# Local attention in windows of 64 keys back: row sums from a column of ones, division of the outputs, normalisation on GpSimd, half of the exponentials in one instruction, scores from 64-row operands in two banks

## The diff under test

In the stage `window`:

- V gets a column of ones for each head (65 columns). The product with V now takes the transposed exponentials as the stationary operand (128 x 128) and streams the 65 columns of V, so its output is tokens x (64 features, sum). The sum over the exponentials on VectorE is gone; VectorE divides the outputs (reciprocal and multiplication, for 4 heads at a time), TensorE transposes them (4 transposes), and ScalarE copies them as before. The multiplication of the exponentials on GpSimd is gone.
- q and k are both multiplied by their inverse norms on GpSimd, before the transposes; the sum of the two rotary terms stays on GpSimd, in halves of 256.
- The two rotary terms come from one VectorE instruction over 1024 elements per q or k (three before), with the table of the second permuted on the host; the sum of the squares is one reduction over 1024 (two before), and the floor of 1e-24 is a maximum with a second column.
- Keys are no longer kept with zeros: even heads are scored on rows 0 to 63 and odd heads on rows 64 to 127 of the array, the two into different banks, one matmul of 128 columns per head.
- Odd heads take 4 exponentials of 128 from PSUM as before. For even heads VectorE subtracts the maximum into SBUF (128 x 512), and one exponential of 512 works in place.
- The token shift is done by TensorE (a product with a shift matrix for the second half of the features), with one copy in place of two; the tile with the shifted input is double. The output products run a step later, and the pipeline drains in 8 steps rather than 7.

In the diff "..." stands for removed lines (they stand in the listing of the kernel before) and for declarations left out.

```diff
--- before.py
+++ after.py
@@ -2156,10 +2156,12 @@
 INNER = WH * WD
 HALF = WD // 2
 PAIRS = WH // 2
...
+DRAIN = 8
+HEAD_COLS = WD + 1
+X_AT = 4 * HEAD_COLS
+
+
+def phase_window(chain, block, name, x_in, x_out, wqkv_in, wo_in, tables_in, q_scale_in, k_scale_in, ident_in, shift_in, mask_in, consts_in):
@@ -2172,47 +2174,45 @@
         sb, ps, sem = ph.sb, ph.ps, ph.sem
         wqkv, wo = sb("wqkv", [D, 3 * INNER]), sb("wo", [128, PAIRS, D])
         ident, identb, maskb = sb("ident", [128, 128]), sb("identb", [128, 128], BF16), sb("maskb", [S, S], BF16)
...
+        shift, maskf, consts = sb("shift", [S, S]), sb("maskf", [S, S]), sb("consts", [128, 4])
+        tables, scales = sb("tables", [S, 4, WD]), sb("scales", [S, 4, WD])
         x, xr, R = ([sb(f"{n}{u}", [S, GB, D]) for u in range(2)] for n in ("x", "xr", "R"))
...
+        xs = [sb(f"xs{i}", [D, S]) for i in range(2)]
+        sq, ss, floor = sb("sq", [S, 2 * WH, WD]), sb("ss", [S, 2 * WH, 2]), sb("floor", [S, 2 * WH])
         rn = [sb(f"rn{i}", [S, 2 * WH]) for i in range(2)]
...
+        AB = [sb(f"AB{j}", [S, 2, WH, WD]) for j in range(2)]
         rot = [[sb(f"rot{j}{i}", [S, WH, WD]) for i in range(2)] for j in range(2)]
...
+        V = [sb(f"V{b}", [S, WH, HEAD_COLS]) for b in range(GB)]
+        qT, kT = sb("qT", [128, PAIRS, S]), sb("kT", [128, PAIRS, S])
+        neg_max = sb("neg_max", [S, 2, PAIRS])
+        P, PT = [sb(f"P{i}", [S, 2, PAIRS, S]) for i in range(2)], sb("PT", [S, 2, PAIRS, S])
+        rec, on = sb("rec", [S, 2, PAIRS]), sb("on", [S, PAIRS, 2, WD])
+        oT = [sb(f"oT{i}", [128, PAIRS, S]) for i in range(2)]
+        pQ, pK, pV, pO = (ps(n, [S, 512]) for n in ("pQ", "pK", "pV", "pO"))
         pT = [ps(f"pT{i}", [128, 4, S]) for i in range(2)]
...
+        pS = [ps(f"pS{j}", [S, PAIRS, S]) for j in range(2)]
+        outs = [p[:, 0:PAIRS * HEAD_COLS].rearrange("p (c d) -> p c d", d=HEAD_COLS) for p in (pO, pV)]
+        pX = pO[:, X_AT:X_AT + S]
...
         h0, h1 = slice(0, HALF), slice(HALF, WD)
...
+        pairs = [(wqkv[:, :], wqkv_in), (ident[:, :], ident_in), (shift[:, :], shift_in), (tables[:, :, :], tables_in),
+                 (consts[:, :], consts_in), (maskf[:, :], mask_in), (wo[:, :, :], wo_in)]
+        pairs += [(scales[:, row, :], scale_in.partition_broadcast(S))
+                  for row, scale_in in enumerate((q_scale_in, q_scale_in, k_scale_in, k_scale_in))]
...
-        KQ = (1, 0)
+        SET_UP = 7
+        EXPS = PAIRS + 1
         def seq(n):
@@ -2243,29 +2243,30 @@
         @block.gpsimd
         def _(pool):
             ph.enter(pool, "pool")
...
+
+            def normalise(n, i, at, j):
+                pool.wait_ge(rn_done, n + 1)
+                pool.wait_ge(rot_added, n * 4 + 2 * at + 2)
+                nc.gpsimd.tensor_tensor(rot[j][i][:, :, :], rot[j][i][:, :, :],
+                                        rn[i][:, WH * j:WH * j + WH].unsqueeze(2).to_broadcast([S, WH, WD]), ALU.mult).then_inc(normed, 1)
+
+            def add(n, i, at, j):
+                pool.wait_ge(ab_done, n * 2 + at + 1)
+                if seq(n - 2):
+                    pool.wait_ge(t_ready, (n - 2) * 2 + at + 1)
+                for to, fr in ((h0, h1), (h1, h0)):
+                    nc.gpsimd.tensor_tensor(rot[j][i][:, :, to], AB[j][:, 0, :, to], AB[j][:, 1, :, fr], ALU.add).then_inc(rot_added, 1)
+
             for s, g, u, b in seq_steps(pool):
...
+                if seq(s - 2):
+                    normalise(s - 2, b % 2, 0, 1)
+                    normalise(s - 2, b % 2, 1, 0)
                 if seq(s - 1):
...
+                    add(s - 1, (b - 1) % 2, 0, 1)
+                    add(s - 1, (b - 1) % 2, 1, 0)
+                if b == 3 and there(g - 2):
                     pool.wait_ge(summed, (g - 1) * GB)
+                    pool.nop(nofuse=True)
                     pool.dma_start(x_out[g - 2, :, :, :], R[u][:, :, :]).then_inc(stored[u], 16)
             for u in range(2):
                 pool.wait_ge(stored[u], 16 * (NG // 2))
@@ -2275,86 +2276,122 @@
         def _(pe):
             ph.enter(pe, "pe")
             pe.wait_ge(ph.consts_in, all_consts)
-            pe.wait_ge(set_up, 4)
             for s, g, u, b in seq_steps(pe):
...
                 if seq(s - 4):
                     n, i = s - 4, b % 2
...
+                    for j in (1, 0):
+                        pe.wait_ge(exp_done, n * EXPS + (PAIRS if j else EXPS))
+                        if j and seq(s - 3):
+                            pe.wait_ge(t_copied, (s - 3) * 2 + 1)
+                        elif j:
                             pe.wait_ge(pt_copied, n * 2)
...
+                        elif seq(s - 6):
+                            pe.wait_ge(ot_copied, s - 5)
+                        else:
+                            pe.wait_ge(t_copied, (s - 3) * 2 + 2)
+                        for c in range(PAIRS):
+                            last = nc.tensor.transpose(pT[j][:, c, :], P[i][:, j, c, :], ident[:, :])
+                        last.then_inc(pt_ready, 1)
                 if seq(s):
                     if b == 0:
                         pe.wait_ge(loaded[u], (g - u) * 8 + 16)
                     if seq(s - 1):
...
+                        pe.wait_ge(xs_copied, s)
+                    if seq(s - 5):
+                        pe.wait_ge(on_done, (s - 5) * 2 + 1)
+                    nc.tensor.matmul(pX[0:64, :], x[u][:, b, 0:64], ident[:, :], start=True, stop=True)
+                    nc.tensor.matmul(pX[64:128, :], x[u][:, b, 64:128], shift[:, :], start=True, stop=True).then_inc(xt_ready, 1)
+                if seq(s - 1):
+                    n, i = s - 1, (b - 1) % 2
+                    pe.wait_ge(xs_copied, n + 1)
+                    if seq(n - 1):
+                        pe.wait_ge(ab_done, (n - 1) * 2 + 1)
+                    nc.tensor.matmul(pK[:, :], xs[i][:, :], wqkv[:, INNER:2 * INNER], start=True, stop=True).then_inc(k_ready, 1)
+                    if seq(s - 5):
+                        pe.wait_ge(on_done, (s - 5) * 2 + 2)
+                    elif seq(n - 1):
+                        pe.wait_ge(v_copied, n)
+                    nc.tensor.matmul(pV[:, :], xs[i][:, :], wqkv[:, 2 * INNER:3 * INNER], start=True, stop=True).then_inc(v_ready, 1)
+                if seq(s - 2):
+                    n, i = s - 2, b % 2
+                    pe.wait_ge(normed, n * 2 + 1)
+                    if seq(s - 4):
+                        pe.wait_ge(pt_copied, (s - 4) * 2 + 1)
+                    elif seq(n - 1):
+                        pe.wait_ge(t_copied, (n - 1) * 2 + 1)
+                    for c in range(PAIRS):
+                        last = nc.tensor.transpose(pT[1][:, c, :], rot[1][i][:, 2 * c:2 * c + 2, :].rearrange("p h d -> p (h d)"),
+                                                   ident[:, :])
+                    last.then_inc(t_ready, 1)
+                if seq(s - 1):
+                    n, i = s - 1, (b - 1) % 2
+                    if seq(s - 7):
+                        pe.wait_ge(summed, s - 6)
+                    elif seq(n - 1):
+                        pe.wait_ge(ab_done, n * 2)
+                    nc.tensor.matmul(pQ[:, :], xs[i][:, :], wqkv[:, 0:INNER], start=True, stop=True).then_inc(q_ready, 1)
+                if seq(s - 2):
+                    n, i = s - 2, b % 2
+                    pe.wait_ge(normed, n * 2 + 2)
+                    if seq(s - 4):
+                        pe.wait_ge(pt_copied, (s - 4) * 2 + 2)
+                    elif seq(n - 1):
+                        pe.wait_ge(t_copied, (n - 1) * 2 + 2)
+                    for c in range(PAIRS):
+                        last = nc.tensor.transpose(pT[0][:, c, :], rot[0][i][:, 2 * c:2 * c + 2, :].rearrange("p h d -> p (h d)"),
+                                                   ident[:, :])
+                    last.then_inc(t_ready, 1)
+                    if isinstance(n, int) and n == 0:
+                        pe.wait_ge(set_up, SET_UP)
+                    if seq(n - 1):
+                        pe.wait_ge(exp_done, n * EXPS)
+                    for j in range(2):
+                        nc.tensor.matmul(pS[j][:, :, :], identb[:, :], maskb[:, :].unsqueeze(1).to_broadcast([S, PAIRS, S]),
+                                         start=True, stop=False, skip_group_check=True)
                 if seq(s - 4):
                     n = s - 4
...
+                    for at, j in enumerate((1, 0)):
+                        pe.wait_ge(pt_copied, n * 2 + at + 1)
+                        if seq(n - 1):
+                            pe.wait_ge(on_done, (n - 1) * 2 + j + 1)
+                        if j == 0 and seq(s):
+                            pe.wait_ge(xs_copied, s + 1)
+                        if j == 1 and seq(s - 1):
+                            pe.wait_ge(v_copied, s)
+                        for c in range(PAIRS):
```

(162 more changed lines are left out.)

178 lines of the change are left out of this document (5 added, 173 removed).

## What the kernel has to compute

```python
h = shift_token(x)                      # second half of the features comes from the token before
q, k, v = split(h @ wqkv, 3)            # 128 x 512 each: 8 heads of 64
q = l2norm(q) * q_scale                 # t / max(norm(t), 1e-12), for each token and head
k = l2norm(k) * k_scale
q, k = rotary_xpos(q, k)                # q*cos*s + rotate_half(q)*sin*s ; k with 1/s
sim = (8 * q) @ k.T                     # for each head, 128 x 128
sim = where((j > i) | (j < i - 64), -max, sim)
out = softmax(sim) @ v
x = x + out @ wo
```

## Baseline

| what | value |
|---|---|
| median of 3 runs | 3722.03 us (3720.81 to 3723.74) |
| the profiled execution | 3730.87 us, span 3729.1 us, mean granted TensorE clock 0.945 |
| TensorE busy in the span | 3083.3 us (83%) |
| VectorE busy | 2761.7 us (74%) |
| ScalarE busy | 2539.7 us (68%) |
| GpSimd busy | 1309.0 us (35%) |
| the two `window` stages: first and last start of the K product | 2036.2 us, 3516.5 us |
| one steady stretch of 100 us in the first (2400 to 2500 us): busy | TensorE 89.15, VectorE 86.91, ScalarE 84.87, GpSimd 47.76 us |
| in the same stretch | 10 sequences: 10.0 us for one |

### Profiler output for the unedited kernel

The page is one execution under the profiler, slowest core; times in us unless marked ns, Lnnn a source line. Parts: engine busy times, 40 slices in busy tenths (PEclk is TensorE's granted clock), DMA queues, the critical chain, the costliest instruction groups (busy, mean ns, idle before and its releaser), DMA issues. The chain is left out here.

```text
span 3729.1 us, 79673 instructions
## 1 busy us (share of the span) xinstructions
PE 3083.3 (83%) x23892; PEld 2192.5 (59%) x23892; DVE 2761.7 (74%) x7214; ACT 2539.7 (68%) x5664; POOL 1309.0 (35%) x1671
## 2 busy tenths in 40 slices
PE   6759998777997387888886888888898898888888
PEld 3326777456887265666554566666654566666654
DVE  6866666754665766888787888888754888888766
ACT  6647776544665245777675888888754788888855
POOL 0011121574444112333333444444421444444433
PEclk8869998898999698999998999999999999999999
DMA  4123333332222644555422000000011000000021
GB/s 155 59 93 86 90 97 115 97 109 68 61 63 67 203 143 136 178 173 173 130 68 80 12 18 23 20 17 23 28 51 60 10 21 23 17 20 23 31 71 56
DMA packets 170819, 276.48 MB, mean 74 GB/s; under 512 B 26042, under 2 KB 100964, under 8 KB 169956
## 3 DMA queue, kind: packets, MB, share of 16 engines
q1 hardware_dynamic: 133876, 146.54, 13.5%
q0 software_dynamic: 36576, 117.92, 9.4%
q10 hardware_dynamic: 176, 9.58, 0.8%
HBM read 196.43 MB, written 87.11 MB: 76 GB/s over the span
## 5 line engine op out<-in xcount | busy, mean ns | idle before, releaser
L2257 POOL TENSOR_TENSOR window_P<-window_P,window_rec 128x512 f32<-128x512 f32 x256 | 265.7, 1038 | 573.3 <-DVE window_rec L2456 573.3
L2381 ACT ACTIVATE window_P<-window_pS,window_bias,window_rn 128x128 f32<-128x128 f32 x1024 | 371.7, 468 | 5.7 <-DVE window_bias L2489 2.8
L2265 POOL TENSOR_TENSOR window_rot<-window_A,window_B 128x512 f32<-128x512 f32 x256 | 326.0, 1273 | 133.4 <-DVE window_B L2443 133.4
L2318 PE MATMUL window_pS<-window_kTm,window_qT 128*128 128x256 f32 x1024 | 268.5, 385 | 0.0
L2452 DVE TENSOR_REDUCE window_total<-window_P 128x4 f32<-128x512 f32 x256 | 175.5, 686 | 108.8 <-ACT window_P L2381 108.8
L2411 ACT ACTIVATE window_PT<-window_pT 128x512 f32<-128x512 f32 x256 | 139.1, 596 | 171.5 <-PE window_pT L2328 171.5
L1750 DVE SCALAR_TENSOR_TENSOR moe_Hf<-moe_pU,moe_act_g 128x512 f32<-128x512 f32 x208 | 143.4, 689 | 141.0 <-PE moe_pU L1496 86.4
L1607 ACT ACTIVATE moe_act_g<-moe_pG 128x512 f32<-128x512 f32 x208 | 125.8, 605 | 153.0 <-PE moe_pG L1496 107.5
L2318 PEld LDWEIGHTS window_pS<-window_kTm,window_qT 128*128 128x128 f32 x1024 | 199.6, 195 | 36.9 <-issue 1.1
L1428 POOL DMA_INDIRECT expert_rows<-moe_y,moe_xt x144 | 150.4, 1044 | 169.4 <-ACT moe_y L1562 130.4
L809 DVE TENSOR_REDUCE cross_top<-cross_pS 128x4 f32<-128x308 f32 x256 | 121.6, 477 | 118.4 <-PE cross_pS L623 111.1
(11 more groups left out here) (370 smaller groups left out, 9841.5 us busy)
## 6 DMA issues: line engine op xcount, KB each, us to landing
cross_bias<-in_bias POOLq DMA_DIRECT2D x62, 616.0 KB, 4.9
geglu_x<-tokens SPq DMA_DIRECT2D x48, 256.0 KB, 2.8
expert_slots<-in_empty_slots ACTq DMA_DIRECT2D x1, 9360.0 KB, 33.6
moe_xt<-expert_slots SPq DMA_DIRECT2D x36, 260.0 KB, 2.8
cross_x<-tokens SPq DMA_DIRECT2D x32, 256.0 KB, 3.2
cross_xr<-tokens SPq DMA_DIRECT2D x32, 256.0 KB, 3.4
moe_X<-expert_rows SPq DMA_DIRECT2D x16, 512.0 KB, 4.6
ffn_x<-tokens SPq DMA_DIRECT2D x32, 256.0 KB, 2.7
```

The costliest lines, as they stand in the source:

```text
L2257: nc.gpsimd.tensor_tensor(P[i][:, h, :], P[i][:, h, :], rec[:, h].unsqueeze(2).to_broadcast([S, 4, S]), ALU.mult).then_inc(p_normed, 1)
L2265: nc.gpsimd.tensor_tensor(rot[j][i][:, :, :], A[j][:, :, :], Bm[j][:, :, :], ALU.add).then_inc(rot_done, 1)
L2318: last = nc.tensor.matmul(pS[j][:, 2 * c:2 * c + 2, :], qT[:, 2 * j + c, :], kTm[:, 2 * j + c, :, :], start=False, stop=(c == 1), skip_gro ...
L2381: nc.scalar.activation(P[i][:, h, :], pS[h // 4][:, h % 4, :], ACT.Exp, bias=bias[:, h:h + 1], scale=rn[i][:, h:h + 1]).then_inc(exp_done, 1)
```

## Expected

A loop of waits through TensorE, VectorE and ScalarE, about 10.3 to 10.4 us a sequence against 10.0, was to bound the kernel: 0.33 us more for 128 sequences, 42 us, plus a few for the drain, 3764 us, range 3650 to 3850.

## Measured

The kernel now needs 1.8% more time.

| | time (us) |
|---|---|
| before | 3722.9 (3720.8 to 3724.3, 4 runs) |
| after | 3791.9 (3787.1 to 3793.9, 4 runs) |
| ratio | 1.0181, 95% interval 1.0167 to 1.0195 |

The change makes the kernel 69 us, 1.8%, slower.

The account below looks back on a forecast made before the run.

Parts of the forecast that it names:

- VectorE and ScalarE win, and it doesn't help: Window stages, per sequence: VectorE loses some 3.5 us and gains some 1.5, ScalarE loses about 1.7; slower still likelier, 0.60.
- The 64-row scores either overlap or save nothing: Scores on TensorE: from 2.05 to about 1.1 us a sequence if 64-row products overlap, else nothing saved.
- The product with V goes from 1.1 to 1.7 us: TensorE, per sequence: 16 loads of 128 columns to stream 65, about 0.1 us each, 1.7 us against 1.1.
- TensorE works 9.0 to 10.2 us for a sequence: Window stages: TensorE's work goes from 8.9 us a sequence to between 9.0 and 10.2.
- the favourable case: Scores overlap and loop closes better: TensorE at 9.1 us plus 0.3 of waits, 9.4 us a sequence, 3645 us.
- TensorE waits for VectorE before the shift: After the scores, VectorE's maxima, subtraction and division take 2.8 us before the next input shift; TensorE has 2.3 of work.
- The loop closes at 10.3 to 10.4 us: Per sequence: VectorE 2.8 us, shift and K product 1.3, ScalarE 3.7, VectorE's rotary, sums and floor 2.6.
- The time of 3764 us: Whole kernel: 0.33 us more for 128 sequences, 42 us, plus a few for a drain one step longer.

## Review

### Why the direction of the prediction was right and the ring closed later than it said

**What made the kernel slower.** The kernel went from 3722.9 to 3791.9 us because a ring of waits, run once per sequence, became longer: in steady work 10.77 us in place of 10.03. The ring goes from the scores (TensorE) over the maxima, the subtraction and the division (VectorE) to the input shift and the K product (TensorE), over the square and a copy (ScalarE), and over transposes, Q product, mask and the product with V (TensorE) back to the scores. The largest new piece in it is the product with V. With the column of ones the transposed exponentials stand in the array, so 128 columns are loaded to stream 65, and the product takes 1.83 us of TensorE, 1.03 before. With the old orientation put back alone (64 columns loaded, 128 streamed, heads in pairs on column halves) it took 1.02 us and the kernel 3717.7 us, 0.9971 of before: the whole loss and a little more. The second piece is the order on VectorE: maxima, subtraction and division one after the other hold up the next sequence's input shift. With the subtraction gone the kernel took 3738.4 us, with the division alone moved ahead of the maxima 3731.4 us, with both 3743.3 us, for both remove the same wait. Each of these undoes most of the loss by itself, so the parts can't be summed to 69 us; they are members of one ring.

**"VectorE and ScalarE win, and it doesn't help": right.** In the 100 us from 2400 us VectorE's busy time fell from 86.9 to 64.2 us, ScalarE's from 84.9 to 60.1, and the kernel became slower. For a sequence that is 8.7 to 6.9 us (some 2.0 less was forecast) and 8.5 to 6.5 (1.7 less was forecast). Both have idle time that the ring leaves them.

**"The 64-row scores either overlap or save nothing": they overlap.** The trace of before had shown overlap only for column halves. The scores took 1.09 us, and 1.84 us with 128-row operands, with which the kernel was 4.2% slower than before and not 1.8%. The Trainium skill, TensorE: Matmul & The Clock Gate, "Part 3: Packing small matmuls — row/col tiling", says that matmuls in different row groups of the array run concurrently; the trace agrees, with a factor of 1.84/1.09 = 1.7 for two. The saving was over-sized, though: the forecast went from 2.05 us, which was busy time. From start to start the scores of before took 2 x 0.86 = 1.72 us, so 0.63 us were saved and not 0.95.

**"The product with V goes from 1.1 to 1.7 us": right in kind, too small.** From start to start it went from 1.03 to 1.83. The estimate came from small products in the expert stage at half clock, about 0.1 us an instruction at full clock. It is 1.83/16 = 0.114 us for 128 columns standing, and 1.02/16 = 0.064 us for 64 in pairs. The same page of the Trainium skill, "LDWEIGHTS (loading the stationary operand)", gives a load as columns / 1.2 ns and independent of the rows: an estimate of 0.107 us for 128 columns, 0.053 for 64. The measured spacings are 7 and 20% above these, and their ratio is 1.8 where the page's is 2.

**"TensorE works 9.0 to 10.2 us for a sequence": inside, but not where its own terms put it.** The low end stood for scores that overlap, and they do; yet TensorE was busy 9.9 us of 10.77 (91.95% of the stretch), 0.8 more than the 9.1 of the favourable case. The two terms above explain 0.5 of it (0.3 from the scores, 0.2 from the product with V); the rest was not followed. So the favourable case, 9.4 us a sequence and 3645 us, was out of reach.

**"TensorE waits for VectorE before the shift": right.** The prediction gave 2.8 us of VectorE against 2.3 us of TensorE's work. Its own parts, three times 0.68 and 0.6, add up to 2.6; the trace shows the rest as hand-overs between instructions (0.14 us ahead of the subtraction, 0.15 from the end of the division to the shift). In the trace 2.7 to 2.8 us pass from the start of the maxima to the shift, and TensorE waits 0.34 to 0.53 us. With three of the four output transposes left out the wait became 0.86 us and the time stayed 3792.0 us, so work in that place is free.

**"The loop closes at 10.3 to 10.4 us": the step that was mis-sized.** The prediction closed it from the K product over ScalarE's copies to the square of q and then over rotary terms, sums and floor on VectorE. Measured on that branch in a step of 10.79 us: 2.71 us from the maxima to the shift (2.8 said), 1.59 to the end of the K product (1.3 said), 3.39 on ScalarE (3.7 said), 2.57 on VectorE (2.6 said), together 10.3 us as forecast, with two misses of 0.3 us that cancel. But VectorE then stood idle for 0.53 us before the maxima, because the scores weren't there. The other branch was longer, and it closed the ring: 2.71 to the shift, 1.59 to the end of the K product, 1.23 for ScalarE's square and the copy of the transposed exponentials, and then 5.1 us of TensorE without a pause, over k transposes, Q product, q transposes, mask, product with V and scores, and 0.15 to the maxima. That sum is 10.8. Where the product with V was made 0.8 us shorter, VectorE's branch took over, with no wait between floor and maxima, and a sequence took 10.16 us in steady work. So the prediction added up the branch that was not the longest. It missed 0.4 us of each steady sequence.

**The time of 3764 us is nearer to the measured 3791.9 than this step deserves, and that is luck.** The forecast was 0.33 us more for each of 128 sequences, 42 us, and a few for the drain. Measured were 0.74 us in steady work, which would be 95 us for 128; the first sequences of a stage ran faster than that, so the steps of both stages gave 75, and the time outside of them, expected to grow, fell by 12.

### What to carry to other kernels

With in-order engines and single PSUM tiles, write the ring down with durations, and both branches wherever it forks; work in a place where an engine waits anyway was free here, and relief of VectorE and ScalarE where they had idle time bought nothing. Take the pace from steady work, not from a mean that contains the filling of the pipeline (10.77 against 10.64 us here). Turning a product round so that a column of ones can give the sums had its price on TensorE: 128 columns loaded for 65 streamed took 1.8 times as long as the paired 64-column form. And when an instruction is added to an in-order engine, look at what stands behind it: moving the division ahead of the maxima, with no work changed, gained 60 us.

### What the runs showed of the hardware

- Two 64-row products (32-bit, 128 columns streamed, into two banks) ran 1.7 times as fast as the same count with 128 rows: 16 instructions in 1.09 and 1.84 us. The change of row count was the only one between these two kernels. The forecast had left open whether they would gain at all.
- TensorE was busy 95.5 us of 100 with the same instructions in another order; at 92 it had looked full, and 0.32 us less work for each sequence still changed nothing.
- Eight 32-bit instructions with 128 columns standing took 0.84 and 0.99 us with 65 columns streamed and 0.90 us with 128 streamed.
- A subtraction of 128 x 512 from PSUM on VectorE took 0.69 us and the exponential of 512 elements from SBUF 0.64 us, where four exponentials of 128 from PSUM took 1.12 us in a row: the wider form saved ScalarE some 0.5 us and cost VectorE 0.69 us.
